# Later slots for the last norm, later down blocks, and row sums split anew between GpSimd and VectorE

**Trace summary.** One profiled execution on the slowest core, in us unless ns is written; L12 is line 12 of the kernel. 1 busy time (PEld: TensorE's weight loads), 2 busy tenths in 40 slices (PEclk: granted clock), 3 DMA queues, 4 the chain that ended last, 5 costly groups with the idle time before them and its releaser, 6 DMA issues.

```text
span 1218.8 us, 16265 instructions; the slowest of 8 cores (1208.7 to 1218.8 us)
## 1 busy us (share of the span) xinstructions
PE 1118.3 (92%) x5120; PEld 504.6 (41%) x5120; DVE 822.7 (68%) x1177; ACT 365.5 (30%) x439; POOL 278.0 (23%) x300
## 2 busy tenths in 40 slices
PE   6899989986899999999999688999999999999875
PEld 2344444433344444444444233444444444444332
DVE  3432468797785687578766855686768568756865
ACT  3322454453331222122222323222223122212323
POOL 0002667430001211220122043001220221121034
PEclk9899999997999999999999899999999999999988
DMA  8433442655643581556356666342564358155414
GB/s 240 139 105 110 158 147 97 163 164 191 159 74 87 155 169 23 152 123 143 67 157 141 179 231 193 64 79 64 156 141 84 87 156 173 19 156 128 98 41 166
DMA packets 46595, 157.81 MB, mean 129 GB/s; under 512 B 4656, under 2 KB 4656, under 8 KB 46000
## 3 DMA queue, kind: packets, MB, share of 16 engines
q1 hardware_dynamic: 36144, 119.03, 28.8%
q0 software_dynamic: 10368, 37.75, 20.3%
HBM read 145.23 MB, written 49.28 MB: 160 GB/s over the span
## 4 chain that ended last, share of the span: by engine, by line
PE 69%; DVE 13%; issue 8%; DMA 4%; POOL 3%; ACT 2%; DVEq 1%; SPq 0%; POOLq 0%; ACTq 0%
PE pp L551 38%; PE pp L494 19%; PE pp L431 9%; DMA uf<-ut_pre 2%; DVE stat L770 2%; DVE hh L857 2%; POOL rstd L351 1%; PE pp L450 1%; DVE xb L819 1%; ACT xb L595 1%; DMA xb<-x_s 1%; PE pp L462 1%; DMA out<-xb 1%; DVE hF L883 1%; DVE g L880 1%
## 5 line engine op out<-in xcount | busy, mean ns | idle before, releaser
L551 PE MATMUL pp<-X,wgu 128*128 128x512 bf16 x2688 | 595.7, 383 | 13.8 <-DVE v_sb L913 5.2
L551 PEld LDWEIGHTS pp<-X,wgu 128*128 128x128 f16 x2688 | 263.7, 99 | 340.7 <-issue 34.7
L494 PE MATMUL pp<-wd,hh 128*128 128x512 f16 x1344 | 298.4, 381 | 37.9 <-DVE wd L849 22.5
L494 PEld LDWEIGHTS pp<-wd,hh 128*128 128x128 bf16 x1344 | 131.0, 98 | 202.4 <-issue 49.2
L416 POOL TENSOR_TENSOR xb<-xb,p 128x512 f32<-128x512 f32 x32 | 40.5, 1265 | 427.6 <-ACT p L717 426.4
L431 PE MATMUL pp<-u_hi,w_hi 128*128 128x512 bf16 x256 | 100.0, 390 | 15.6 <-DVE u_lo L730 15.1
L664 ACT CAST hh<-hF 128x2048 bf16<-128x2048 f32 (+1 forms) x48 | 80.9, 1685 | 90.3 <-DVE hF L883 83.7
L675 ACT COPY p<-pp 128x512 f32<-128x512 f32 x48 | 28.1, 585 | 242.4 <-PE pp L551 242.4
L431 PE MATMUL pp<-u_lo,w_hi 128*128 128x512 bf16 x256 | 99.7, 390 | 0.0
L431 PE MATMUL pp<-u_hi,w_lo 128*128 128x512 bf16 x256 | 99.4, 388 | 0.0
L857 DVE TENSOR_TENSOR hh<-hF,hh 128x2048 bf16<-128x2048 f32 (+1 forms) x48 | 96.7, 2018 | 0.0
(11 more groups left out here) (86 smaller groups left out, 1142.3 us busy)
## 6 DMA issues: line engine op xcount, KB each, us to landing
x_s<-xb SPq DMA_DIRECT2D x64, 512.0 KB, 7.3
xb<-x_s SPq DMA_DIRECT2D x64, 512.0 KB, 4.8
wgu<-wgu POOLq DMA_DIRECT2D x48, 512.0 KB, 7.1
wd<-wd POOLq DMA_DIRECT2D x24, 512.0 KB, 15.5
uf<-ut_pre SPq DMA_DIRECT2D x16, 512.0 KB, 5.9
uf<-ut_main SPq DMA_DIRECT2D x16, 512.0 KB, 3.7
xb<-u_main SPq DMA_DIRECT2D x16, 512.0 KB, 5.6
out<-xb SPq DMA_DIRECT2D x16, 512.0 KB, 3.1
```

Of the source, the lines that this page charges most:

```text
L494: t = e.matmul(bank(4 + BANK[idx]), hh[(G * GU + u) % NSL][:, o:o + P], part(wd[u], D_OP[idx]), start=u == 0 and lo == 0 and not GOES_ON[idx],
L551: t = e.matmul(bank(BANK[idx]).rearrange("p (g t) -> p g t", g=4), wgu[i % NW][:, o:o + P], x_rhs(X_OP[idx], lo, dc), start=dc == 0 and lo ...
```

**Old kernel.**

| | before |
| --- | --- |
| median of three runs | 1223.27 us |
| the profiled execution, time / span | 1220.74 / 1218.8 us |
| TensorE busy | 1118.3 us (92%) |
| VectorE busy | 822.7 us (68%) |
| ScalarE busy | 365.5 us (30%) |
| GpSimd busy | 278.0 us (23%) |
| mean granted TensorE clock, slowest core | 0.975 |

**Reference program.**

```python
# u: (4, 4096, 1024); N = 256; HIDDEN = 3072
lam = sigmoid(u @ Wl.T + bl);  Bu = u @ Wb.T
h_t = lam_t * h_(t-1) + Bu_t                  # scan over the 4096 steps
x = layernorm(u + h @ Wc.T + u * Dp)
wg, wu, wd = (w_int.astype(f32) / 127 for w_int in (w_gate, w_up, w_down))
x = layernorm(x + (silu(x @ wg.T) * (x @ wu.T)) @ wd.T)
```

**Patch.** The six last slots of the first norm follow the products 2, 7, 12, 17, 22 and 26 instead of 2, 5, 8, 11, 14 and 17 (counted from 0). The down blocks of a group start one block later. In a down block GpSimd adds P1 to three quadrants of the rows and P5 to one, and VectorE adds the PSUM banks to the rows directly, where it had formed P1 plus a bank in two buffers that GpSimd and VectorE then added to the rows. The sums of down weights and of the next half's first gate/up weights stand elsewhere in VectorE's program, and the last two norms of the first half stand in the next half's first gate block. The other edits rename the semaphores that go with this.

```diff
-DOWN_AT = {(0, "gate"): (0,), (0, "up"): (1, 2), (1, "gate"): (3,),
-           (1, "up"): (), (2, "gate"): (), (2, "up"): ()}
+DOWN_AT = ({(0, "gate"): (), (0, "up"): (0, 1), (1, "gate"): (2,), (1, "up"): (3,)},
+           {(0, "gate"): (), (0, "up"): (0, 1, 2), (1, "gate"): (3,), (1, "up"): ()})
...
+TAIL = (2, 7, 12, 17, 22, 26)
...
-            return S_FF + g // 3 if g % 3 == 2 and S_FF + g // 3 < S_END else None
+            return S_FF + TAIL.index(g) if g in TAIL else None
...
-                    if u == 1 and w == 1:
+                    if (u, w) == ((1, 1) if n // GU == NG - 1 else (2, 0)):
...
-                    e.wait_ge(s_p5, k + 1)
                     for c in range(2):
                         e.wait_ge(d_xb[2 * (i % 2) + c], 16 * (NQ // NXB + i // 2 + 1))
+                    e.wait_ge(s_p1, k + 1)
+                    for row in (part(a, 1), part(b, 0), part(b, 1)):
+                        e.tensor_tensor(out=row, in0=row, in1=p1[:, :], op=OP.add).then_inc(s_a1, 1)
+                    e.wait_ge(s_p5, k + 1)
+                    e.wait_ge(s_a1, 3 * i + 3)
                     e.tensor_tensor(out=part(b, 1), in0=part(b, 1), in1=p5[:, :], op=OP.add).then_inc(s_a5, 1)
-                    e.wait_ge(s_v, k + 1)
-                    e.tensor_tensor(out=part(a, 1), in0=part(a, 1), in1=v_sb[:, :], op=OP.add).then_inc(s_av, 1)
-                    e.wait_ge(s_w, k + 1)
-                    e.tensor_tensor(out=part(b, 0), in0=part(b, 0), in1=w_sb[:, :], op=OP.add).then_inc(s_aw, 1)
...
-                    e.wait_ge(s_w, K_DN[i - 1] + 1)
+                    e.wait_ge(s_r22, i)
...
-                    e.wait_ge(s_v, k + 1)
+                    e.wait_ge(s_q6, i + 1)
...
+                        if idx == P5 and m >= 1 and n == 0 and w == 0:
+                            for c in range(2):
+                                norm(NQ + m * 8 - 2 + c, 2 + c)
...
-                    e.wait_ge(s_w, k)
+                    if BLOCKS[k - 1][0] == "down":
+                        e.wait_ge(s_a1, 3 * i)
+                    else:
+                        e.wait_ge(s_w, K_GU.index(k - 1) + 1)
...
-                    if n == NG - 1 and at[0] == 3:
+                    if m == NM - 1 and n == NG - 1 and at[0] == 3:
                         for c in range(2):
                             norm(NQ + m * 8 + 6 + c, 2 * (i % 2) + c)
...
-                        if idx == P1 and (w == 1 or i == 0):
-                            if i + 1 < len(K_GU):
-                                sum_gu(i + 1)
+                        if idx == P1 and (i == 0 or w == 1 and n < NU - 1):
+                            sum_gu(i + 1)
+                        if idx == P1 and w == 1 and n == NU - 1:
+                            sum_wd(G, 2)
+                        if idx == P1 and w == 1 and u == 0 and n >= GU:
+                            sum_wd(G - 1, 2)
...
-                            if left_low is not None and w == 0 and u == 0:
-                                low(left_low, 1)
-                                left_low = None
...
-                    if w == 1 and i + 2 < len(K_GU):
+                    if w == 1 and n < NU - 1:
                         sum_gu(i + 2)
-                    if u == 2 and w == 0:
+                    if n // GU == NG - 1 and (u, w) == (2, 0):
                         sum_wd(G, 0)
                         sum_wd(G, 1)
-                    if u == 2 and w == 1:
-                        sum_wd(G, 2)
+                    if n // GU < NG - 1 and (u, w) == (2, 1):
+                        sum_wd(G, 0)
+                    if n // GU >= 1 and (u, w) == (0, 0):
+                        sum_wd(G - 1, 1)
                 else:
...
-                    for c in range(2):
-                        e.wait_ge(d_xb[2 * (i % 2) + c], 16 * (NQ // NXB + i // 2 + 1))
                     e.wait_ge(s_dq, 7 * i + P6 + 1)
-                    e.wait_ge(s_p1, k + 1)
-                    if BLOCKS[k - 1][0] == "down":
-                        e.wait_ge(s_av, i)
-                    e.scalar_tensor_tensor(out=v_sb[:, :], in0=bank(5), scalar=SQ, in1=p1[:, :],
-                                           op0=OP.mult, op1=OP.add).then_inc(s_v, 1)
+                    e.wait_ge(s_a1, 3 * i + 1)
+                    e.scalar_tensor_tensor(out=part(a, 1), in0=bank(5), scalar=SQ, in1=part(a, 1),
+                                           op0=OP.mult, op1=OP.add).then_inc(s_q6, 1)
                     e.wait_ge(s_dq, 7 * i + P2 + 1)
+                    e.wait_ge(d_xb[2 * (i % 2)], 16 * (NQ // NXB + i // 2 + 1))
                     e.scalar_tensor_tensor(out=part(a, 0), in0=bank(4), scalar=SQ, in1=part(a, 0),
                                            op0=OP.mult, op1=OP.add).then_inc(s_r11, 1)
                     e.wait_ge(s_dq, 7 * i + P7 + 1)
-                    if BLOCKS[k - 1][0] == "down":
-                        e.wait_ge(s_aw, i)
-                    e.scalar_tensor_tensor(out=w_sb[:, :], in0=bank(5), scalar=SQ, in1=p1[:, :],
-                                           op0=OP.mult, op1=OP.add).then_inc(s_w, 1)
-                    e.wait_ge(s_w, k + 1)
+                    e.wait_ge(s_a1, 3 * i + 2)
+                    e.scalar_tensor_tensor(out=part(b, 0), in0=bank(5), scalar=SQ, in1=part(b, 0),
+                                           op0=OP.mult, op1=OP.add).then_inc(s_q7, 1)
                     e.wait_ge(s_a5, i + 1)
-                    e.tensor_tensor(out=part(b, 1), in0=part(b, 1), in1=w_sb[:, :],
-                                    op=OP.add).then_inc(s_r22, 1)
+                    e.scalar_tensor_tensor(out=part(b, 1), in0=bank(5), scalar=SQ, in1=part(b, 1),
+                                           op0=OP.mult, op1=OP.add).then_inc(s_r22, 1)
                     e.wait_ge(s_dq, 7 * i + P3 + 1)
-                    e.wait_ge(s_av, i + 1)
+                    e.wait_ge(s_q6, i + 1)
                     e.scalar_tensor_tensor(out=part(a, 1), in0=bank(6), scalar=SQ, in1=part(a, 1),
                                            op0=OP.mult, op1=OP.add).then_inc(s_r12, 1)
                     e.wait_ge(s_dq, 7 * i + P4 + 1)
-                    e.wait_ge(s_aw, i + 1)
+                    e.wait_ge(s_q7, i + 1)
                     e.scalar_tensor_tensor(out=part(b, 0), in0=bank(7), scalar=-SQ, in1=part(b, 0),
                                            op0=OP.mult, op1=OP.add).then_inc(s_r21, 1)
...
+                    if m < NM - 1 and n == NG - 1 and at[0] in (1, 2):
+                        sum_gu(2 * NU * (m + 1) + at[0] - 1)
```

More of the change, by code:

```diff
@@ L67 @@
                 BLOCKS.append((_kind, _m, _U))
-                BLOCKS += [("down", _m, _n - 1, q) for q in DOWN_AT[_u, _kind] if _n]
+                BLOCKS += [("down", _m, _n - 1, q) for q in DOWN_AT[_n == NG - 1].get((_u, _kind), ()) if _n]
     BLOCKS += [("down", _m, NG - 1, q) for q in range(4)]
@@ L192, in build_nc @@
         s_hhi, s_hlo = S("hh_hi"), S("hh_lo")
-        s_a5, s_av, s_aw = S("acc_p5"), S("acc_v"), S("acc_w")
+        s_a1, s_a5, s_q6, s_q7 = S("acc_p1"), S("acc_p5"), S("acc_P6"), S("acc_P6_P7")
         s_r11, s_r22, s_r12, s_r21 = S("r11"), S("r22"), S("r12"), S("r21")
@@ L536, in _ @@
                         if idx == P6 and i >= 1:
-                            e.wait_ge(s_w, K_GU[i - 1] + 1)
+                            e.wait_ge(s_w, i)
                         if idx == P5 and i >= 1:
@@ L544, in _ @@
                         if idx == P7:
-                            e.wait_ge(s_v, k + 1)
+                            e.wait_ge(s_v, i + 1)
                         if idx == P3:
@@ L673, in _ @@
                             if k >= 1:
-                                e.wait_ge(s_w, k)
+                                if BLOCKS[k - 1][0] == "down":
+                                    e.wait_ge(s_a1, 3 * (K_DN.index(k - 1) + 1))
+                                else:
+                                    e.wait_ge(s_w, i)
                             e.copy(out=p1[:, :], in_=bank(0)).then_inc(s_p1, 1)
@@ L910, in _ @@
                             e.wait_ge(s_p1, k + 1)
-                            if k >= 1 and BLOCKS[k - 1][0] == "down":
-                                e.wait_ge(s_av, K_DN.index(k - 1) + 1)
                             e.tensor_tensor(out=v_sb[:, :], in0=p1[:, :], in1=bank(1),
@@ L928, in _ @@
                             e.wait_ge(s_gp, 7 * i + P7 + 1)
-                            if k >= 1 and BLOCKS[k - 1][0] == "down":
-                                e.wait_ge(s_aw, K_DN.index(k - 1) + 1)
                             e.tensor_tensor(out=w_sb[:, :], in0=p1[:, :], in1=bank(1),
                                             op=OP.add).then_inc(s_w, 1)
-                            e.wait_ge(s_w, k + 1)
+                            e.wait_ge(s_w, i + 1)
                             e.wait_ge(s_p5, k + 1)
```

**Effect.** Change in run time: -0.59%.

The changed kernel took 1215.22 us (median of six runs), the kernel before 1221.47 us in the same comparison: a ratio of 0.9941, 95% interval 0.992 to 0.9961. It is faster by about 7 us, where 28 were forecast; 1215 us lies above the range. Each median includes runs in which one die's cores were granted a lower TensorE clock; the ratios leave these out.

What follows compares the result with a forecast made beforehand. TensorE bounds the kernel (92% busy), so only its removed idle time counts: 1223 - 12 (norm tail) - 10 (group boundaries) - 8 (ends, net) = 1193; with something lost to the longer GpSimd path, 1195 us, range 1181 to 1211.

Steps and rivals of the forecast that it cites:

- GpSimd's cost at the ends: Ends of a half: GpSimd's addition behind row statistics costs 2 us in each of three later down blocks, 6 per end.
- What removing the wait for the weight sums is worth: Ends of a half: the 12.09 us wait shrinks to what the last hidden tile's low parts need, about 9 us gained each.
- The copy behind ScalarE's last two norms: End of a half: the P1 copy no longer stands behind ScalarE's last two norms, 2 us gained, once.
- The tail of the first norm: Last row blocks normalised between gate/up products: five products between slots instead of three cover the chain, 12 us gained.
- The six group boundaries: Between groups of three hidden tiles: later down blocks and spread sums remove nearly all waits, 2 us each, 10 us gained.
- The other 24 down blocks: Away from the ends: GpSimd's three additions just done in time; if not, 2 us wait each, 48 us, giving 1241 us.

**Why the prediction was wrong.**

The direction was right and the size was not: 28 us forecast, about 7 measured. The step that failed is the size of the gains. The forecast added up 42 us of waits that TensorE would lose, and took off 12 us for GpSimd's new addition in the down blocks at the two ends of a half. Of the 42 us only about 20 came: 13 at the ends where 20 were forecast, 2 in the tail of the first norm where 12 were, 5 at the group boundaries where 10 were. GpSimd's addition then took back as much as was forecast, which is most of what came: with only the eight down blocks at the two ends put back to the old way of adding, the kernel took 1203.04 us instead of 1215.22, and its two ends 12.3 us less (51.4 and 59.3 us instead of 55.1 and 67.9). So the main cause of the small gain is that about 20 us of waits went instead of 42, against a new cost of 12 us.

- **GpSimd's cost at the ends: right in sum, in part by luck.** GpSimd's new addition stands in its program behind the row statistics of the block before, and the fifth product of each block waits for it. The forecast took this as 2 us of waiting in each of six blocks, 6 us per end and 12 in all; measured it is 3.7 and 8.6, 12.3 in all. But only about half is waiting: TensorE's six waits for the second bank took 16.9 us, and 10.4 with the old way of adding, about 1 us less in each. The rest is mostly slower products at the second end, which the forecast did not have: the 168 products there took 44.41 us of TensorE's time at a mean granted clock of 0.82, and 38.27 us at 0.91 with the old way (on the slowest core of each).
- **What removing the wait for the weight sums is worth: too large, by half.** The step said that the 12.09 us wait at a half's end would shrink to what the hidden tile's low halves need, 9 us gained at each end. Freed of GpSimd's addition, the first end took 51.4 us against 54.5 before the change and the second 59.3 against 64.9: 3.1 and 5.6 us. The low halves need more than the 3 us that this leaves them: in the changed kernel TensorE waited 3.67 and 1.08 us for them at the first end and 3.31 and 0.66 at the second. The second end had less to give in the first place: before the change its wait was 10.37 us and not 12.09. And at the first end, with the old way of adding, about 6.9 us were won up to the second block's fifth product (22.3 us from the end's start instead of 29.2), and 3.9 of them lost again in the two blocks behind it: VectorE waited 1.79 us for the rows on their way back from DRAM, weight sums stood ahead of a bank, and 42 products took 10.91 us instead of 9.22.
- **The copy behind ScalarE's last two norms: right, and worth more.** The step gave 2 us for a copy of P1 that no longer stands behind two norms. The wait of 2.54 us after the first half is gone, and the products behind it no longer run slower, about 4.3 us together.
- **The tail of the first norm: 12 us forecast, about 2 measured** (126.1 us for seven blocks instead of 128.0). With the old slots put back alone the kernel took 1218.53 us, 3 us more than with the new ones by the medians and 2 by the ratios (0.9959 and 0.9941 of the kernel before, with intervals that overlap). The step took the wait for the length of the norm's own chain, which more products between slots would cover; it is this mechanism that was wrong. The trace shows the statistics ready at 281.04 us and the norm starting at 290.34, behind casts of the hidden tile in ScalarE's program. With the norm put ahead of them, the time fell to 1209.45 us, about 4 us by the ratios (their intervals just overlap), at the unchanged distance between slots, and no wait for a norm was left. The Trainium skill, in Perfetto Trace Analysis, section Tensor Engine Instruction, says that ScalarE, VectorE and GpSimd are strictly first in, first out; the 9.3 us between 281.04 and 290.34 agree.
- **And the wider slots moved a wait rather than removing it.** The last slot now stands in the fourth block, where VectorE does it and the weight sums before the next bank: TensorE waited 4.96 us for that, in all 8.4 us for VectorE on the slowest core where it had waited 4.2. With the old slots put back alone it waited 4.5 us again, and 15.3 instead of 11.2 for normalised rows, so the slots moved the wait. That VectorE's order in the fourth block is the reason is read from the trace alone; the wait did not change when the norm went ahead (8.3 us).
- **The six group boundaries: 10 us forecast, about 5 measured** (2.2 us in the first half, and in the second 7.3 less the 4.3 of the copy). The waits for the hidden tile's low half vanished there, but those for VectorE stayed: 3.5 us in the first half where there had been 1.5. VectorE's sums, spread out, still stand ahead of its banks in the blocks where they now are. The gate/up weights issued at 449.80 us landed 13.7 us later, against a median of 7.5, and VectorE's sums waited for them; that they stood behind the down weights, which are now loaded one block later, is likely and not shown. All of this is read from the trace alone.
- **The other 24 down blocks: right.** The forecast said that GpSimd's additions would be done in time there, and named 2 us of waiting in each as the way to a slower time. All six waits for the second bank, 16.9 us, lie at the two ends.

**What to carry to other kernels.**

When work moves to a less busy engine, look at what stands before it in that engine's program at the tightest place: GpSimd was 23% busy before the change, but at the ends its new addition stood behind the statistics of the block before, and this cost 12.3 us. When an engine waits for a step that is late, look whether that step's inputs were late too; if they were ready, the cure is its place in its engine's order, and more distance only moves the wait. And a long wait that is removed is worth only the time to the next one that stood hidden behind it, so price the next wait before the sum: here 4.0 to 4.8 us of waiting stood behind waits of 10.37 and 12.09 us.

**What the runs showed of the hardware.**

Products ran slower after quite similar waits in one place and not in another: 42 products took 9.22 us after a wait of 2.58 us at the first end, and 10.62 after one of 2.59 at the second. The clock that was granted around the second end also differs from core to core of one execution, 0.82 to 0.92 with the end blocks as before; the 168 products there took about 38 to 42 us by core, and 41 to 45 in the changed kernel. Windows over the second end (PE, PEld, DVE, ACT and POOL busy, clock, DMA share, GB/s), the changed kernel:

```profile
1143.00:1211.00 68.00, 44.41 (x168) 17.49 (x166) 34.94 (x57) 17.44 (x18) 28.10 (x40) 0.82 0.26 93
```

and with the end blocks as before:

```profile
1141.00:1200.00 59.00, 38.27 (x168) 16.06 (x165) 37.75 (x57) 18.06 (x18) 24.08 (x36) 0.91 0.31 107
```

A granted clock of 1 is 2.4 GHz, so a stretch at 0.82 is a mix of the two levels, 2.4 and 1.2 GHz; the same 168 products are worth 6.1 us more in it. The mean takes in the waits too: before the change this end had 0.86, with the long wait of 10.37 us in it, and its products took only 38.45 us.

```profile
1154.00:1219.00 65.00, 38.45 (x168) 16.44 (x168) 39.38 (x61) 18.07 (x18) 24.12 (x36) 0.86 0.27 97
```

One move of the change did take work off its engine: VectorE's addition of two buffers in SBUF, beside GpSimd's additions, had taken much longer than an addition of the same size with one input from PSUM. From the groups of instructions by line (busy, mean ns of one), the kernel before:

```profile
L987 DVE TENSOR_TENSOR xb<-xb,w_sb 128x512 f32<-128x512 f32 x32 | 51.7, 1615 | 5.9 <-DVE w_sb L983 5.9
```

and one of the additions that take its place in the changed kernel:

```profile
L995 DVE SCALAR_TENSOR_TENSOR xb<-pp,xb 128x512 f32<-128x512 f32 x32 | 22.1, 689 | 5.2 <-POOL xb L423 4.1
```

The Trainium skill, in SBUF — State Buffer, section Who interferes with whom, says that a VectorE instruction with two inputs in SBUF contends with a GpSimd instruction that reads SBUF, and one with at most one, outside the modes that use two ports, does not; 1615 against 689 ns agree. Two inputs in SBUF alone do not cost it: the hidden tile's products (line 877 of the kernel before, both inputs in SBUF, the same size) took 676 to 687 ns. VectorE's busy time fell by 22.8 us (822.7 to 799.9), but VectorE did not bound the kernel, and TensorE's waits for it at the group boundaries grew all the same.
